# Graph layer: node pass two steps ahead in place of three, fourteen steps of rows gathered early in place of ten

### What does this kernel compute?

```python
x, src, dst, edge_attr_64 = ...      # (100000, 96), (25000,), (25000,) sorted, (25000, 64)
h = jnp.maximum(_layernorm(x, axis=-1), 0.0)
concat = jnp.concatenate([h[src], h[dst], edge_attr], axis=-1)
gates = jax.nn.sigmoid(concat @ W_e + b_e)
messages = jax.nn.softplus(concat @ W_n + b_n)
h_new = jax.ops.segment_sum(gates * messages, dst, num_segments=n)
edge_count = jnp.clip(jax.ops.segment_sum(ones, dst, num_segments=n), 1.0, None)[:, None]
return x + (h + h_new / edge_count)
```

### What was edited?

The node pass leads the edge pass by two steps (LEAD), not three, and the parts that are tied to LEAD move with it: the places, the one-hot tables and the loads of their low bytes. There are ten spare gather buffers, from column 21504 of `dst_t`, in place of six from column 23040. So fourteen steps are gathered early in place of ten, and their waits let two go per step of VectorE. On ScalarE the two copies of the picked columns stand earlier in the step.

```diff
--- before.py
+++ after.py
@@ -28,7 +28,7 @@
 BY_DVE = 3
 NEAR = 32
 PAD = float(1 << 20)
-LEAD = 3
+LEAD = 2
 AHEAD = 2
 EPS = 1e-5
 SLACK = AHEAD * CHUNK - (TB - 1) * (CHUNK // TB)
@@ -47,9 +47,9 @@
 CELLS = 2 * BLOCKS + 1
 LINE = 4 * BLOCKS
 LOWS = 3
-SPARES = 6
+SPARES = 10
 EARLY = NS + SPARES
-SPARE_COL = 23040
+SPARE_COL = 21504
 LOOK = 4 * P
 assert STEPS * TB == TILES and STEPS * CHUNK >= NODES > (STEPS - 1) * CHUNK and LOOK - P > REACH
 
@@ -381,7 +381,7 @@
                     sp.wait_ge(place_done, 3)
                     sp.dma_start(place_row[0:1, :].rearrange("a (p b) -> a p b", b=LINE)[:, :, 0:CELLS],
                                  place_i[0:HALVES, :]).then_inc(place_loaded, 16)
-                    for g in range(LOWS, 2 * LOWS):
+                    for g in range(LOWS, LOWS + 2):
                         load_low(sp, g)
 
             for i in range(STEPS + NS):
@@ -437,7 +437,7 @@
             look()
             for i in range(EARLY):
                 if i >= NS:
-                    pool.wait_ge(stats_done, i - NS + 2)
+                    pool.wait_ge(stats_done, (i - NS) // 2 + 2)
                 gather(i)
             i = EARLY
             for j in range(STEPS):
@@ -534,6 +534,7 @@
                         act.wait_ge(place_loaded, 16)
                         act.wait_ge(ones_done, 3)
                     at = [first_at(act, 2 * d + h) for h in range(2)]
+                    pick_columns(d, 0, at[0])
                 if runs_step(n):
                     if runs_step(n - NS):
                         act.wait_ge(node_stored[n % NS], chunk_dmas(n - NS))
@@ -542,6 +543,8 @@
                     wait(act, trans_done, k + 1)
                     wait(act, z_done, k)
                     nc.scalar.activation(src_t[0:D, :, :], trans_ps[0:D, :, :], ACT.Copy).then_inc(trans_out, 1)
+                if runs_step(d):
+                    pick_columns(d, 1, at[1])
                 if runs_step(n):
                     norm_nodes(n, u, 4, 5)
                 if last_rows(i):
@@ -559,13 +562,9 @@
                     nc.scalar.activation(log1p[j % 2][:, :, :], log1p[j % 2][:, :, :], ACT.Exp, scale=-1.0).then_inc(decay_done, 1)
                 if runs_step(n):
                     norm_nodes(n, u, 6, 7)
-                if runs_step(d):
-                    pick_columns(d, 0, at[0])
                 if runs_step(j):
                     wait(act, decay_done, j + 1)
                     nc.scalar.activation(log1p[j % 2][:, :, :], log1p[j % 2][:, :, :], ACT.Ln, bias=1.0).then_inc(log1p_done, 1)
-                if runs_step(d):
-                    pick_columns(d, 1, at[1])
                 if runs_step(n):
                     norm_nodes(n, u, 7, R - BY_DVE - 4)
                 if runs_rows(i) and not last_rows(i):
@@ -578,8 +577,8 @@
                     norm_nodes(n, u, R - BY_DVE - 3, R - BY_DVE).then_inc(node_norm_done, 1)
                 if ends(i, 0):
                     sigmoid(j)
-                if 0 <= i < GROUPS - 2 * LOWS:
-                    load_low(act, i + 2 * LOWS)
+                if 0 <= i < GROUPS - LOWS - 2:
+                    load_low(act, i + LOWS + 2)
                 if runs_step(k):
                     wait(act, same_done, 2 * (k - 1))
                     act.dma_start(dst_across[k % 2][:, :, :].rearrange("p t e -> p (t e)"),
@@ -822,7 +821,7 @@
                     wait(dve, dve_part_done, n + 1)
                     nc.vector.tensor_scalar(node_out[n % NS][:, R - BY_DVE:R, :], node_out[n % NS][:, R - BY_DVE:R, :], 0.0, None,
                                             ALU.max).then_inc(dve_norm_done, 1)
-                if i == -2:
+                if i == 1 - LEAD:
                     places()
                     one_hot(0)
                     one_hot(1)
@@ -832,8 +831,8 @@
 
                 if now:
                     node_stats(c, 3, R - TB)
-                if 2 <= i + 3 < GROUPS:
-                    one_hot(i + 3)
+                if 2 <= i + LEAD < GROUPS:
+                    one_hot(i + LEAD)
                 if runs_step(i):
                     dve.wait_ge(gathered[edge_buffer[i]], 16 * TB * edge_count[i])
                 for r in range(TB):
```

### What does the profiler show before the change?

How to read it: one execution, slowest core, us unless ns; L and a number is a source line. 1 busy time by engine, 2 the same in 40 slices (tenths; PEclk the granted TensorE clock), 3 DMA queues, 4 the chain that set the end, 5 groups by cost and what they waited for, 6 DMA issues and landing times.

```text
span 677.9 us, 15181 instructions
## 1 busy us (share of the span) xinstructions
PE 524.2 (77%) x3726; PEld 501.0 (74%) x3726; DVE 565.4 (83%) x2565; ACT 506.8 (75%) x1281; POOL 517.2 (76%) x404
## 2 busy tenths in 40 slices
PE   0348899999998899898899986998888789668400
PEld 0347788889897898887898976988788689568400
DVE  7899999999999999999999887999988888654300
ACT  2267898989889989889889787899888778654200
POOL 5742488888888888888888888888788888888883
PEclk9999989969699888999888878798989887797755
DMA  8676888998888989898979898889897895664331
GB/s 205 145 182 187 201 208 207 210 219 202 209 212 206 213 194 222 185 237 190 228 173 246 157 204 210 151 207 211 189 228 154 189 219 105 128 118 40 39 23 11
DMA packets 259848, 119.68 MB, mean 177 GB/s; under 512 B 236596, under 2 KB 250292, under 8 KB 259764
## 3 DMA queue, kind: packets, MB, share of 16 engines
q1 hardware_dynamic: 211380, 84.44, 48.9%
q0 software_dynamic: 34576, 18.40, 21.5%
q10 hardware_dynamic: 13808, 15.87, 7.7%
HBM read 71.75 MB, written 48.07 MB: 177 GB/s over the span
## 4 chain that ended last, share of the span: by engine, by line
POOL 32%; DVE 32%; issue 13%; PE 11%; ACT 5%; DMA 4%; ACTq 1%; POOLq 1%; DVEq 0%; SPq 0%
POOL out L432 22%; DVE stats L727 8%; POOL edge_x L418 7%; PE pick_ps L994 6%; DVE node_out L798 6%; POOL dst_t L418 3%; DVE node_out L818 3%; ACT node_out L498 2%; DMA out<-node_out 2%; DVE stats L847 2%; DVE final L741 2%; PE sums_ps L1006 2%; PE sums_ps L1007 2%; DVE onehot L787 1%; DVE log1p L881 1%
## 5 line engine op out<-in xcount | busy, mean ns | idle before, releaser
L432 POOL DMA_INDIRECT out<-final,scatter_idx x196 | 319.3, 1629 | 59.7 <-issue 58.8
L498 ACT ACTIVATE node_out<-node_x,shift,rstd 128x96 f32<-128x96 f32 x637 | 261.2, 456 | 25.4 <-issue 25.4
L994 PE MATMUL pick_ps<-onehot,node_out 128*96 x1568 | 179.3, 278 | 91.7 <-ACT node_out L498 90.5
L994 PEld LDWEIGHTS pick_ps<-onehot,node_out 128*96 128x96 f32 x1568 | 173.5, 193 | 102.1 <-issue 101.8
L727 DVE BATCH_NORM_STATS2 stats<-node_x 128x6 f32<-128x96 f32 x784 | 160.4, 248 | 0.2 <-DMA node_x<-in_x 0.2
L798 DVE TENSOR_TENSOR node_out<-node_out,node_x 128x192 f32<-128x192 f32 x392 | 133.7, 343 | 17.0 <-DMA edge_x<-in_x,src_idx 8.5
L418 POOL DMA_INDIRECT dst_t<-in_x,src_idx x100 | 100.5, 1005 | 56.6 <-issue 28.0
L418 POOL DMA_INDIRECT edge_x<-in_x,src_idx x96 | 95.0, 990 | 29.3 <-issue 29.0
L1049 PE MATMUL z_ps<-w_src,src_t 97*128 97x192 f32 x392 | 106.0, 353 | 5.1 <-issue 3.9
L1050 PE MATMUL z_ps<-w_dst,dst_t 96*128 96x192 f32 x392 | 100.2, 337 | 0.0
L1051 PE MATMUL z_ps<-w_attr,attr_t 128*128 128x192 f32 x392 | 98.9, 334 | 0.0
(11 more groups left out here) (98 smaller groups left out, 672.9 us busy)
## 6 DMA issues: line engine op xcount, KB each, us to landing
node_x<-in_x SPq DMA_DIRECT2D x48, 768.0 KB
out<-node_out SPq DMA_DIRECT2D x48, 768.0 KB
dst_across<-in_dst_rows ACTq DMA_DIRECT2D x49, 256.0 KB
attr_t<-in_attr_pairs SPq DMA_DIRECT2D x49, 128.0 KB, 8.0
out<-final,scatter_idx POOLq DMA_INDIRECT x196
low_across<-low_pad ACTq DMA_DIRECT2D x44, 64.0 KB
dst_t<-in_x,src_idx POOLq DMA_INDIRECT x100, 5.0
edge_x<-in_x,src_idx POOLq DMA_INDIRECT x96
```

What stands on the lines that cost most here:

```text
L432: nc.gpsimd.indirect_dma_start(out=out, in_=final[j % FINALS][:, t, :], in_offset=None, out_offset=bass.IndirectOffsetOnAxis(ap=scatter_id ...
L498: last = nc.scalar.activation(node_out[n % NS][:, r, :], node_x[n % NS][:, r, :], ACT.Relu, bias=shift[us][:, c:c + 1], scale=rstd[us][:, ...
L994: last = nc.tensor.matmul(pick_ps[h][0:D, bass.ds(to[b], WINDOW)], node_out[d % NS][:, h * BLOCKS + b, :], onehot[:, bass.ds(of[b], WINDOW ...
```

### What were the times without the change?

| what | before |
|---|---|
| median of 3 (lowest to highest) | 679.36 us (678.1 to 680.43) |
| the profiled execution, its time | 679.66 us |
| its span | 677.9 us |
| granted TensorE clock, mean | 0.873 |
| VectorE (DVE) busy | 565.4 us, 83% |
| TensorE (PE) busy | 524.2 us, 77% |
| GpSimd (POOL) busy | 517.2 us, 76% |
| ScalarE (ACT) busy | 506.8 us, 75% |
| DMA | 119.68 MB, 177 GB/s |

### What happened to the run time?

Run time went down by 3.4%.

The changed kernel takes 655.77 us (median of 8 runs, 655.25 to 656.03), the kernel before 678.15 us (median of 8, 677.8 to 680.43). The ratio is 0.9663, 95% interval 0.9652 to 0.9674.

A forecast was written before the change was run, and what follows sets the result against it. The prediction took GpSimd's (POOL's) issue of scatters and gathers to bound the kernel: 80.2 + 562.6 = 642.8, plus 9.7 gives 652.5, and timed runs 1.5 us above that give 654 us, 80% range 643 to 669.

The forecast's parts named there:

- tail: End of the kernel: 9.7 us from the last scatter's issue to the end of the span.
- The bound: GpSimd (POOL) bounds the kernel from about 85 us, issuing 196 scatters with practically only 0.30 us issue time between them.
- The length of the stretch: First scatter to end of the last: four gather steps of 5.11 us move out, 583.0 falls to 562.6 us.
- The start of the stretch: First scatter near 80.2 us, not 85.2: last early gathers let go at 70, then two of 5.1 us.
- The rest of the sum: After the scatters: 9.7 us from last issue to end of span, and timed runs 1.5 us above the span.
- The handover between TensorE and ScalarE: TensorE's z products wait for columns picked in the same step; with copies moved up, 0.2 to 0.5 us per step at most.
- the risk: Strongest way to a slower kernel: handover adds 2.0 us to each of 49 steps, 13.0 us each, ending at 711 us.

### Why was the prediction right, and what it credited wrongly?

The main cause: GpSimd (POOL) issues 196 gathers and 196 scatters. They are about 520 us of work (518.9 busy) and about 120 us of issue pauses, the 0.30 us between two of them in which it waits for nothing that the profile shows (59.4 + 36.4 + 22.9). This sum sets the span, plus whatever POOL stands idle. Before the change it waited 27.7 us for VectorE's statistics in five waits, because only one step of gathers (5.1 us) was let go per step of VectorE. After it, 1.9 us. Of these 25.8 us, 23.2 came back as a shorter span. The rest went into 1.7 us by which POOL's busy time grew, and a few more issue pauses.

This is shown by experiment. With fourteen early steps and two gathers per step, but a lead of three and ScalarE's old order, the kernel takes 655.0 us, as much as with the whole change (655.8 us). With the lead of two and the new order of ScalarE alone, POOL waits 29.5 us and the kernel takes 681.8 us, 0.5% more than before. With the lead of two, the new order and two gathers per step, but ten early steps, it takes 667.3 us. There POOL waits 12.4 us before its first scatter at 71.9 us, and this earliest start of all buys less than the change does.

The prediction added up three terms: the start of the first scatter, the stretch from there to the end of the last, and a tail.

- **The bound.** The prediction took POOL for saturated from the first scatter on. Right: the scatters' pauses are issue time, 0.30 us each, before and after.
- **The length of the stretch.** It took four gather steps of 5.11 us out of 583.0 us and expected 562.6 us. Measured: 562.6 us, and the same with the fourteen early steps alone. In the two kernels with a lead of two and ten early steps it is 582.5 and 584.1 us.
- **The start of the stretch.** It expected the first scatter at 80.2 us, 5.0 us earlier than before, and put this down also to the edge pass's starting one step of VectorE earlier. This is the step that failed: the first scatter started at 82.8 us. The count of VectorE's statistics that lets the last two early gather steps go was reached at 71.9 us in place of 70, and these two steps took 10.9 us in place of 10.2. The first result was ready at 72.2 us and lay there for 10.6 us. With the lead of three and fourteen early steps the first scatter started even earlier, at 81.3 us. The lead's share in the gain was nil. The prediction did not name what makes room for four more gather steps ahead of the scatters, POOL's 27.7 us of waits there.
- **The rest of the sum.** The tail was 9.3 us in place of 9.7, and the timed median stood 1.1 us above the profiled span, not 1.5. The later start less these two is the miss of 1.8 us, 655.8 against 654. The gap itself says little: it sets a median beside the span of one execution, and the profiled execution's own time, 656.4 us, stands 1.7 us above its span.
- **The handover between TensorE and ScalarE.** With the lead of two, TensorE's z products need columns that were picked and copied by ScalarE in the same step. The prediction allowed 0.2 to 0.5 us per step for this, with the copies moved up. In the changed kernel the z products waited for these copies twice, 1.9 us in sum. First to last result, less the waits for landed scatters, VectorE's step is 11.28 us there ((548.1 - 6.7) / 48) and 11.25 us with the lead of three and fourteen early steps ((540.9 - 0.7) / 48). Both kernels are paced by POOL, so this shows that the handover was off the path, not what it would cost on it. The prediction also named the risk, a handover that adds 2.0 us to each step and makes it 13.0 us long, with 711 us as the price. With the two copies put back at their old places this came true and went beyond it: 14.9 us per step, and 813.1 us in the fastest of four executions. An expectation of 655 to 660 us for that kernel counted each engine's work and the moment at which the copy is needed, and overlooked that TensorE's picks and transposes stand behind its z products in program order, which closes a ring.

The Trainium skill, on the page "DMA: Bandwidth & Descriptors", section "SWDGE vs HWDGE vs iDMA", says that for DMAs issued from GpSimd a core of that engine computes the descriptors in software. The trace agrees in that the issue takes POOL's own time: a gather holds it for 0.98 us and an accumulating scatter for 1.58 us (medians). What POOL does in that time the trace does not show. With 392 of them, moving gathers into POOL's idle time pays, and starting them later costs.

### What carries over to other kernels?

Where one engine's issue work adds up to nearly the span, count its idle time from the first instruction on, not only in the steady state: early gates that pace it to another engine's steps are paid in full at the end. Ask of a shortened pipeline who was waiting for the earlier result. If nobody was, the shorter lead is only a new tight wait within the step. Order both engines' programs around it before judging it, and follow the ring of waits, not the sum of work.

### What did the runs show that was not expected?

- A lead shorter by one step needs the right order of two 0.44 us copies: with them late, 813.1 us in the fastest of four executions; with them early, 655.8 us.
- TensorE's granted clock had little to do with the time of the kernels that POOL bounds. It was 0.873 before (677.9 us of span), 0.942 with the change (654.7 us), 0.902 with fourteen early steps alone (653.4 us), and 0.900 with the lead of two and ScalarE's order alone (680.2 us): the last two have nearly the same clock, and spans 27 us apart. In the kernel with the late copies, where TensorE is in the ring that sets the pace, the longer executions had the lower clock: 811.3 us of span at 0.802, 824.5 at 0.788, 841.1 at 0.773, 849.7 at 0.763. Which of the two brought the other about is not shown.
- The share of the chain that ended last did not tell which engine sets the time. POOL had 65% of it in the changed kernel and 13% with fourteen early steps and the lead of three (VectorE 54%), at 655.8 and 655.0 us. That POOL's pauses were all 0.30 us told it in both.
